# Fused multi-head attention with per-sample query weights: the score product's first factor T as four 64x64 products

**Trace summary.** How to read it: one execution, slowest core, us unless ns; L and a number is a source line. 1 busy time by engine, 2 the same in 40 slices (tenths; PEclk the granted TensorE clock), 3 DMA queues, 4 the chain that set the end, 5 groups by cost and what they waited for, 6 DMA issues and landing times.

```text
span 8421.7 us, 288439 instructions
## 1 busy us (share of the span) xinstructions
PE 8107.8 (96%) x91083; PEld 7204.0 (86%) x91083; DVE 6155.1 (73%) x10882; ACT 6153.4 (73%) x12245; POOL 6049.8 (72%) x6948
## 2 busy tenths in 40 slices
PE   6999999999999999999999999999999999999995
PEld 4888888888888888888888888888888888888884
DVE  5677777777777777777777777777777777777775
ACT  2777777777777777777777777777777777777773
POOL 1577777777777777777777777777777777777776
PEclk8999999999999999999999999999999999999997
DMA  1444444444444445444444444444444444444442
GB/s 46 109 132 134 132 133 132 134 132 135 131 135 130 134 132 135 131 134 132 133 133 132 133 132 132 132 133 132 134 131 134 132 134 132 133 132 134 132 126 78
DMA packets 1899855, 1080.88 MB, mean 128 GB/s; under 512 B 1600560, under 2 KB 1811896, under 8 KB 1899827
## 3 DMA queue, kind: packets, MB, share of 16 engines
q1 hardware_dynamic: 1783667, 639.34, 29.8%
q0 software_dynamic: 116160, 441.18, 18.0%
HBM read 238.21 MB, written 216.28 MB: 54 GB/s over the span
## 4 chain that ended last, share of the span: by engine, by line
PE 68%; DMA 12%; SPq 11%; issue 4%; ACT 3%; DVE 1%; POOL 1%; ACTq 0%; POOLq 0%; DVEq 0%
PE ps_t L731 15%; PE ps_s L773 12%; PE ps_y L742 11%; DMA a_sb<-a_tab 11%; PE ps_v L790 10%; PE ps_y L797 6%; PE ps_xt L754 5%; PE ps_pt L783 5%; SPq L275 5%; PE ps_bk L764 3%; SPq L282 3%; ACT xt L651 3%; SPq L264 2%; PE ps_y L695 0%; ACTq L651 0%
## 5 line engine op out<-in xcount | busy, mean ns | idle before, releaser
L356 POOL TENSOR_TENSOR e_sb<-e_sb,sm 100x500 f32<-100x500 f32 x1650 | 1850.2, 1121 | 1251.7 <-DVE sm L552 1243.4
L564 DVE TENSOR_REDUCE mx<-ps_s 100x10 f32<-100x500 f32 x1650 | 1115.2, 676 | 1538.4 <-PE ps_s L773 1426.0
L731 PE MATMUL ps_t<-xt,a_sb 128*128 (+1 forms) x6600 | 1695.2, 379 | 139.0 <-DMA a_sb<-a_tab 138.1
L773 PE MATMUL ps_s<-xbd,t_sb 128*100 128x100 f32 x16500 | 1777.9, 255 | 0.0
L790 PE MATMUL ps_v<-wv,xbd 128*100 128x64 f32 x16500 | 1678.8, 249 | 0.0
L773 PEld LDWEIGHTS ps_s<-xbd,t_sb 128*100 128x100 f32 x16500 | 1604.7, 168 | 37.6
L671 ACT ACTIVATE e_sb<-e_sb 100x500 f32<-100x500 f32 x1650 | 1022.6, 620 | 818.4 <-DVE e_sb L569 774.2
L790 PEld LDWEIGHTS ps_v<-wv,xbd 128*100 128x100 f32 x16500 | 1587.0, 168 | 0.0
L658 ACT ACTIVATE pt_sb<-ps_pt 100x500 f32<-100x500 f32 x1650 | 968.5, 587 | 818.7 <-PE ps_pt L783 735.1
L731 PEld LDWEIGHTS ps_t<-xt,a_sb 128*128 128x128 f32 x6600 | 1228.7, 190 | 387.6 <-issue 256.0
L742 PEld LDWEIGHTS ps_y<-pt_sb,vbd 100*64 100x64 f32 x33000 | 1095.5, 137 | 531.0 <-issue 529.8
(11 more groups left out here) (105 smaller groups left out, 9317.9 us busy)
## 6 DMA issues: line engine op xcount, KB each, us to landing
a_sb<-a_tab SPq DMA_DIRECT2D x1650, 128.0 KB, 2.1
xbd<-xt SPq DMA_DIRECT2D x3300, 62.5 KB, 2.2
yst<-yt SPq DMA_DIRECT2D x330, 625.0 KB, 4.0
xin<-in_x,x_idx POOLq DMA_INDIRECT x660, 3.9
out_y<-o_sb,o_idx POOLq DMA_INDIRECT x660
gb_sb<-gb_scratch,g_idx POOLq DMA_INDIRECT x330, 3.8
xt<-in_w_q SPq DMA_DIRECT2D x1, 128.0 KB, 3.0
g_tab<-gdom_scratch SPq DMA_DIRECT2D x5, 6.4 KB
```

Of the source, the lines that this page charges most:

```text
L356: nc.gpsimd.tensor_tensor(v, v, r, ALU.mult).then_inc(S["e_norm"], 1)
L564: nc.vector.tensor_reduce(out=mx[0:TOK, b, :], in_=sv, axis=AX_X, op=ALU.max).then_inc(S["max_done"], 1)
L731: last = nc.tensor.matmul(ps_t[:, h * HW_:(h + 1) * HW_], a_sb[:, u, h, :, :].rearrange("p s e -> p (s e)"), xt[:, pairs(c), :].rearrange( ...
L773: last = nc.tensor.matmul(ps_s[0:TOK, q * TOK:(q + 1) * TOK], t_sb[:, BUF3[b], q, :, :].rearrange("p h i -> p (h i)"), xbd[:, b, q, :, :]. ...
```

**Timings so far.**

- median of 3 runs: 8415.51 us (8414.46 to 8424.28)
- the profiled execution: 8423.83 us, span 8421.7 us
- mean granted TensorE clock: 0.989 of full speed
- TensorE matmul busy (PE): 8107.8 us, 96%
- TensorE weight loads busy (PEld): 7204.0 us, 86%
- VectorE busy (DVE): 6155.1 us, 73%
- ScalarE busy (ACT): 6153.4 us, 73%
- GpSimd busy (POOL): 6049.8 us, 72%
- DMA: 1080.88 MB in 1899855 packets

**Task.**

```python
keys = jnp.einsum('bfe,eo->bfo', inputs, W_key)
values = jnp.einsum('bfe,eo->bfo', inputs, W_Value)
Wq = W_Query_domains[idx]
querys = jnp.einsum('bfe,beo->bfo', inputs, Wq)
...
scores = jnp.einsum('bihd,bjhd->bhij', q, k) / np.sqrt(HD).astype(np.float32)
attn = jax.nn.softmax(scores, axis=-1)
out = jnp.einsum('bhij,bjhd->bihd', attn, v).reshape(b, f, e)
out = out + jnp.einsum('bfe,eo->bfo', inputs, W_Res)
out = jax.nn.relu(out)
...
out = (out - mean) * jax.lax.rsqrt(var + EPS) * gamma + beta
```

**Patch.** T becomes four products of 64 rows, 64 columns and 250 moving columns per batch, in the order (r, e) = (0,0), (1,1), (0,1), (1,0): r is the half of the partitions that is read, e the half of the output. The products with r = e take x from the block diagonal tile xbd, the others from a new tile xsw, in which the two samples of a pair have changed halves; a_sb and a_tab lose their zeros and half their size. The products of the two values of r write two banks (ps_t2), so that ps_xt has one bank, and the input is transposed and evicted in three lumps of 4, 3 and 3, all in slot u = 3. T stands behind the attention product instead of ahead of it. The tiles xbd and xsw are loaded for two, two and one batches at a time, four DMAs each; the load waits for the evictions of the input only up to the border of its block of five iterations. Setup lines that follow from the changed layout of the heads are left out.

```diff
@@ -43,8 +43,10 @@
 HW_ = W // 2
 RING = 2 * NP
 ROUND = float(3 << 22)
-XT_LUMPS = [(0, 5), (5, 5)]
+XT_LUMPS = [(0, 4), (4, 3), (7, 3)]
 BK_LUMPS = [(0, 3), (3, 3), (6, 4)]
+X_LOADS = [(0, 2), (2, 4), (4, 5)]
+X_LOAD_OF = [0, 0, 1, 1, 2]
 BUF3 = [0, 1, 2, 0, 1]
 AGO3 = [2, 2, 5, 3, 3]
...
-        ps_xt = ctx.enter_context(nc.psum_tensor("ps_xt", [P, 2, 512], F32))
-
-        a_banks = [(ps_xt[:, 0, :], ps_xt[:, 1, :]), (ps_y, ps_bk)]
+            for n in ("ps_s", "ps_pt", "ps_v", "ps_y", "ps_bk", "ps_xt"))
+        ps_t2 = ctx.enter_context(nc.psum_tensor("ps_t2", [P, 2, 512], F32))
+        ps_t = ps_t2[:, 0, :]
+
...
         ident = sb("ident", [P, P])
         perm_id = sb("perm_id", [P, P])
         wv = sb("wv", [P, E])
-        a_tab = sb("a_tab", [P, D, H, 2, E])
+        a_tab = sb("a_tab", [P, D, H, E])
...
-        a_sb = sb("a_sb", [P, U, H, 2, E])
+        xsw = sb("xsw", [P, U, PC, F])
+        a_sb = sb("a_sb", [P, U, H, E])
...
-                for h in range(H):
-                    c0 = h * E + s * HD
+                for r in range(H):
+                    h = r ^ s
+                    c0 = r * E + s * HD
+                    sp.dma_start(wv[s * E:(s + 1) * E, r * HD:(r + 1) * HD],
+                                 w_v[:, h * HD:(h + 1) * HD]).then_inc(S["wvr_in"], 16)
                     sp.dma_start(wres[s * E:(s + 1) * E, c0:c0 + HD],
...
@@ -255,6 +261,18 @@
             sp.wait_ge(S["setup_dve"], 2)
             sp.wait_ge(S["setup_act"], 1)
 
+            def load_x(t, g):
+
+                lo, hi = X_LOADS[g]
+                p0 = chunk(t, lo) % (U * ITS * 2) * PC
+                for s in range(2):
+                    mine, other = slice(s * E, (s + 1) * E), slice((1 - s) * E, (2 - s) * E)
+                    px = bass.ds(p0, (hi - lo) * PC)
+                    sp.dma_start(xbd[mine, lo:hi, :, s, :].rearrange("p u q j -> p (u q) j"), xt[mine, px, :]
+                                 ).then_inc(xb_in[g], 16)
+                    sp.dma_start(xsw[mine, lo:hi, :, :].rearrange("p u q j -> p (u q) j"), xt[other, px, :]
+                                 ).then_inc(xb_in[g], 16)
+
             def body(t, on):
                 for u in range(U):
...
-                        sp.dma_start(a_sb[:, u, :, :, :].rearrange("p h s e -> p (h s e)"),
-                                     a_tab[:, bass.ds(d, 1), :, :, :].rearrange("p a h s e -> p (a h s e)")
+                        sp.dma_start(a_sb[:, u, :, :].rearrange("p h e -> p (h e)"),
+                                     a_tab[:, bass.ds(d, 1), :, :].rearrange("p a h e -> p (a h e)")
                                      ).then_inc(a_in[u], 16)
-
-                        if u == 0 and "xt_on" in on:
-                            sp.wait_ge(S["xt_ev"], t * 2)
-                        ge(sp, S["s_mm"], c - 4)
-                        ge(sp, S["v_mm"], c - 4)
-                        for s in range(2):
-                            r = slice(s * E, (s + 1) * E)
-                            sp.dma_start(xbd[r, u, :, s, :], xt[r, pairs(c), :]).then_inc(xbd_in[u], 16)
+                    if "front" in on and u == 1:
+                        ge(sp, S["v_mm"], (t - 5) * U - 1)
+                        load_x(t, 1)
+                    if "front" in on and u == 2:
+                        ge(sp, S["v_mm"], (t - 5) * U)
+                        load_x(t, 2)
                     if u == 0 and "bk" in on:
                         j = t - 11
...
                                                       bass.ds(j // ITS % 2 * NP, NP)]).then_inc(S["y_in"], 16)
-
-            over(sp, {"front": FRONT, "xt_on": (0, NI + 1), "seventh": (6, 7), "bk": BK, "first bk": (11, 12)}, body)
+                    if "ahead" in on and u == 4:
+
+                        if "front" in on:
+                            sp.wait_ge(S["v_mm"], (t - 5) * U + 2)
+                        sp.sem_inc(S["sp_go"], 1)
+                        sp.wait_ge(S["xt_ev"], (t + 1) // ITS * (ITS * 3))
+                        sp.sem_inc(S["sp_go"], 1)
+                        load_x(t + 1, 0)
+
...
             act.sem_inc(S["setup_act"], 1)
             act.wait_ge(S["gdom_in"], 32)
             act.wait_ge(S["setup_dve"], 2)
+
+            def x_out(t, g, on):
+
+                f0, nf = XT_LUMPS[g]
+                act.wait_ge(S["xt_mm"], t * 3 + g + 1)
+                if "lag" in on and g == 0:
+
+                    act.wait_ge(S["rt_mm"], (t - 5) * U)
+                    act.wait_ge(S["t_mm"], (t - 5) * U)
+                    for b in range(len(X_LOADS)):
+                        act.wait_ge(xb_in[b], (t - 5) * 64)
+                nc.scalar.activation(
+                    xt[:, bass.ds(t // ITS % 2 * NP, NP), bass.ds(t % ITS * FI + f0, nf)],
+                    ps_xt[:, 0:nf * NP].rearrange("p (f q) -> p q f", f=nf), ACT.Copy).then_inc(S["xt_ev"], 1)
...
                         nc.scalar.activation(t_sb[:, b, :, :, :],
-                                             ps_t[:, 0:W].rearrange("p (h q i) -> p q h i", h=H, q=PC),
+                                             ps_t2[:, :, 0:HW_].rearrange("p r (q i) -> p q r i", q=PC),
                                              ACT.Copy).then_inc(S["t_ev"], 1)
...
-                    if "xt" in on and u >= 3:
-                        f0, nf = XT_LUMPS[u - 3]
-                        act.wait_ge(S["xt_mm"], t * 2 + u - 2)
-                        if "lag" in on and u == 3:
-
-                            act.wait_ge(S["rt_mm"], (t - 5) * U)
-                            act.wait_ge(S["t_mm"], (t - 5) * U)
-                            for b in range(U):
-                                act.wait_ge(xbd_in[b], (t - 5) * 32)
-                        xv = ps_xt[:, :, :].rearrange("p a (f q) -> p q (a f)", f=4)
-                        nc.scalar.activation(
-                            xt[:, bass.ds(t // ITS % 2 * NP, NP), bass.ds(t % ITS * FI + f0, nf)],
-                            xv[:, 0:NP, 0:nf], ACT.Copy).then_inc(S["xt_ev"], 1)
+                    if "xt" in on and u == 3:
+                        x_out(t, 0, on)
+                        x_out(t, 1, on)
...
+                    if "xt" in on and u == 3:
+                        x_out(t, 2, on)
...
+            def x_turn(t, g):
+
+                f0, nf = XT_LUMPS[g]
+                ge(pe, S["xt_ev"], t * 3 + g)
+                for f in range(nf):
+                    last = nc.tensor.transpose(ps_xt[:, f * NP:(f + 1) * NP],
+                                               xint[0:NP, f0 + f, :, :].rearrange("p s e -> p (s e)"),
+                                               ident[0:NP, 0:NP])
+                last.then_inc(S["xt_mm"], 1)
...
                     if "front" in on:
                         c = chunk(t, u)
                         if u == 0 and "xt_on" in on:
-                            pe.wait_ge(S["xt_ev"], t * 2)
+                            pe.wait_ge(S["xt_ev"], t * 3)
                         pe.wait_ge(a_in[u], (t - 4) * 16)
+                        pe.wait_ge(xb_in[X_LOAD_OF[u]], (t - 4) * 64)
                         ge(pe, S["t_ev"], c)
-                        for h in range(H):
-                            last = nc.tensor.matmul(ps_t[:, h * HW_:(h + 1) * HW_],
-                                                    a_sb[:, u, h, :, :].rearrange("p s e -> p (s e)"),
-                                                    xt[:, pairs(c), :].rearrange("p q f -> p (q f)"),
-                                                    start=True, stop=True)
-                        last.then_inc(S["t_mm"], 1)
...
-                    if "xt" in on and u >= 3:
-                        f0, nf = XT_LUMPS[u - 3]
-                        if u == 3:
-                            pe.wait_ge(S["xc_done"], t + 1)
-                        ge(pe, S["xt_ev"], t * 2 + u - 3)
-                        for f in range(nf):
-                            last = nc.tensor.transpose(ps_xt[:, f // 4, f % 4 * P:f % 4 * P + NP],
-                                                       xint[0:NP, f0 + f, :, :].rearrange("p s e -> p (s e)"),
-                                                       ident[0:NP, 0:NP])
-                        last.then_inc(S["xt_mm"], 1)
+                    if "front" in on:
+
+                        for r, e in ((0, 0), (1, 1), (0, 1), (1, 0)):
+                            k = slice(r * E, (r + 1) * E)
+                            xs = xbd[k, u, :, e, :] if r == e else xsw[k, u, :, :]
+                            last = nc.tensor.matmul(ps_t2[e * E:(e + 1) * E, r, 0:HW_], a_sb[k, u, r ^ e, :], xs,
+                                                    start=True, stop=True)
+                        last.then_inc(S["t_mm"], 1)
+                    if "xt" in on and u == 3:
+                        pe.wait_ge(S["xc_done"], t + 1)
+                        x_turn(t, 0)
...
-                        pe.wait_ge(xbd_in[b], (t - 4 - (u == 0)) * 32)
...
```

(61 more changed lines are left out.)

**Estimate beforehand.** TensorE, 96% busy, was taken to bound the loop; 8415 - 610 + 80 - 138 + 60 gave about 7,810 us, and busier other engines made it 7,840 us, range 7,650 to 8,250.

**After the run.** New time over old: 1.0044, so close to no change.

The changed kernel takes 8457.72 us (median of 5 runs, 8455.09 to 8459.93), the kernel before 8423.41 us in the same runs: a ratio of 1.0044, 95% interval 1.0029 to 1.0059. It is slower by 0.4%, where 7,840 us were forecast.

A forecast was written before the change was run, and what follows sets the result against it.

The forecast's parts named there:

- T on four quarters: In T: eight passes, four side by side, last 0.47 us plus 0.10 us filling instead of 0.94 us, saving 610 us.
- the order product by product: In T: products start strictly in order, five passes, 1.18 us, 390 us more, about 8,810 us; chance one in five.
- The wait of T for a_sb in each iteration: Ahead of T: 138 us in 321 pieces, from SyncE standing until the previous iteration's input is evicted, go away.
- The border: At 66 block borders the load of x still starts one slot ahead only; about 1 us each, 60 us, stays.
- one slot ahead: At block borders: how early the load of x starts, the ground for leaving about 1 us each.
- T behind the attention product: T moves between two groups of another shape on TensorE; charged 0.05 us per batch, 80 us.
- four equal passes of 0.235 us: T before the change: 0.94 us to ps_y's first instruction, read as four passes, two for each fp32 product.

**Why the prediction was wrong.**

The forecast was 7,840 us, and the kernel took 8,458 us, 0.4% more than before, 618 us off. The main cause is a stall at each border of a block of five iterations, 66 in the run: with the loads of x made independent of the evicted input, and nothing else changed, the kernel took 8,121 us, so these stalls cost 337 us, 5.1 us each. A wait of the attention product behind ScalarE, which the forecast did not have at all, is worth another 200 us once the borders are gone.

- **T on four quarters, forecast to save 0.37 us on each of 1,650 batches: right.** T went from 0.94 to 0.58 us, counted to the start of the next group, 594 us in all. The passes of the four quarters start together, as those of the two halves of the attention product did, and the order product by product, feared as the way to a slower kernel, did not show: that the kernel ended slower has other causes.
- **The wait of T for a_sb in each iteration, 138 us, forecast to go: right,** apart from the borders, where 250 us are put down to it; with x independent of the evicted input 0.9 us were left.
- **The border, charged with 1 us each, 60 us: this is the step that failed.** Its size was guessed from "one slot ahead". The path is longer than a slot: the third lump of the input is evicted 1 us into the last slot, the four loads leave SyncE's queue one after another in 2.8 us, and TensorE starts 4.3 us after the last one is out. That is 7.4 us from eviction to start, while TensorE is done with its slot 3.6 us after the eviction. TensorE stands for 3.8 us and then works at half clock, so that the next slot takes 1.4 to 2.7 us longer; a block takes 4.97 us more than five undisturbed iterations. By the code, the kernel before could bear late loads of x better: T read the ring itself, and only the scores, one slot later, read the copy; its profile has no stall at the borders. The new T reads nothing but copies, so the change moved the need for them a slot ahead, which the forecast did not weigh. That last step is read from the code; no run gave T the ring back. That the small load of a_sb is queued behind the loads of x is not the cause: with it issued ahead of them the kernel took 8,444 us, 14 us less.
- **T behind the attention product, charged with 0.05 us per batch, 80 us, for the change of shape: too small, and a wait was left out.** The change of shape itself takes about 0.10 us in four slots of five, about 130 us (an estimate from the steps told below). The wait is the larger part. Before, T lay between the residual and the attention product and gave ScalarE 0.94 us more to evict the transposed weights. With T behind, the product waits 0.70 us for them, 180 us in all, in the slot after ScalarE's squares and copy of the input. With T put back ahead the kernel took 8,319 us, 139 us less; with the borders gone as well, the same move was worth 200 us (8,121 to 7,921 us).
- **What stays.** With both waits gone the kernel took 7,921 us, 502 us less than before, where T's 594 and the 138 us make 732 us. The 230 us between are 0.7 us in an iteration, put down from the trace and not tried: the step from the residual (a full array) to a split group takes 0.57 instead of 0.48 us, in four slots of five, about 0.4 us (before, a like step was part of T's 0.94 us, which the forecast read as four equal passes of 0.235 us: they start 0.21 us apart, the last one 0.30 us ahead of the attention product, so that this part of T's saving only moved); three lumps of input in place of two take 1.26 us and make the scores between them 0.12 us longer, against 1.18 us before; and 0.15 us of the wait for the transposed weights are left.

Why the last load of x lands 4.5 us after the start of its issue at a border (4111.65 to 4116.12), against a median of 2.7 us counted the same way, stays open. The DMA engines are on average busy for 0.98 of the time from 4111.8 to 4115.0 and for 0.19 of it from there to 4116.6, but no run took the other traffic away. Nor did a run take apart the rest of the path, the late eviction and the four loads in one queue.

**What to carry to other kernels.**

When a product is made to read a loaded copy in place of the source, follow the data from its producer through the queue of loads to the new reader, and add up issue and landing: a shorter product shortens the room that this path has. When a step is moved in an engine's order, look at what other engines did during it; it may have been the room for an eviction. A border that is met once in five iterations is invisible in a timeline of any other iteration, so a saving is to be read from whole blocks.

**What the runs showed of the hardware.**

- Four float32 products of 64 rows and 64 columns on the four quarters run side by side: 250 columns take 0.58 us for all, to the start of the next group, where two products of the full array took 0.94 us.
- From the residual on the full array to a group on halves or quarters the step takes 0.57 us, to another group on the full array 0.48 us. The Trainium skill, TensorEngine Tiling (Array Packing), Key Properties, says that a change of the tiling mode drains the engine; this trace agrees for the change from the full array to a split one, with about 0.10 us. In the kernel before the same shows between T and the attention product (0.30 us from T's last pass, where its passes start 0.21 us apart). From the attention product the step takes 0.72 us, to T on quarters and to transposes on the full array alike.
- After standing for 3.8 us at a full granted clock and starting again at 4116.71, TensorE was granted 0.50 of it (1.2 instead of 2.4 GHz) for about 3.4 us, from 4116.9 to 4120.3, and was busy all that time; that slot took 5.64 us instead of 4.21 us. At the next border the clock fell while TensorE still stood (4.0 us, up to 4240.50) and was low for about 6.8 us, from 4239.8 to 4246.6; that slot took 6.89 us.
